# Joining the sums over states to D * xc: accumulating float32 transposes in place of products with an identity

## The chip, the cores and the metric

The kernel runs as one program on the 8 cores of one Trainium2 chip. Each core takes one of the 8 batch items (`x` and `ctx_1024`, 512 tokens by 256 features) and all of the weights; the cores exchange nothing. The metric is device microseconds of the slowest core. Engines are named as in the profile: PE is TensorE's matmul side and PEld its weight load, DVE is VectorE, ACT ScalarE, POOL GpSimd, SP SyncE.

## The reference, cut to what matters

A pre-norm decoder layer: a six times repeated selective state-space block, then an mLSTM cross attention, then a gated feed-forward block. The change lies in the first part, which is also three quarters of the time:

```python
def _mamba_block(u, ...):                      # L = 512 tokens, ED = 512 channels, N = 16 states
    xz = u @ W_in; xs, z = xz[..., :ED], xz[..., ED:]
    xc = silu(causal_conv(xs) + conv_b)
    dt, Bm, Cm = split(xc @ W_x)
    delta = softplus(dt @ W_dt + b_dt)
    dA = exp(delta[..., None] * A)
    dBx = delta[..., None] * Bm[:, :, None, :] * xc[..., None]
    h = scan over tokens of h[t] = dA[t] * h[t-1] + dBx[t]
    y = einsum('blen,bln->ble', h, Cm) + Dp * xc
    return (y * silu(z)) @ W_out
for _ in range(6):
    x = (_mamba_block(rmsnorm(x)) + x) + x
```

## The kernel before

**Tiling and stages.** Each of the six layers is cut into two halves of T = 256 tokens, so there are 12 stages, `s` = 0 to 11. Channels lie on partitions: EC = 4 groups `c` of 128 channels, taken as two pairs `p`. A stage has 16 steps, one for each state `n`; step `m` = 16 * s + n. The code's outer loop variable `w` runs over windows: in window `w` the steps of stage `w` run, beside the back part of stage `w - 1` and the front part of stage `w + 1`. A window has 32 slots `q`, two to a step.

**A step.** POOL writes dx * B_n for all 512 channels into one of six buffers `hb` (L674, one 128x1024 product). ACT writes the decay exp(delta * A) into PSUM (L475). DVE runs the scan in place in `hb`, one instruction for each pair (L753). PE transposes the scanned state to tokens on partitions, for each block `j` of 128 tokens four 128x128 float32 transposes into a PSUM bank of `ht` (L579, three banks). DVE then multiplies by C_n, which is one number for each partition now, and adds into `acc` (L775; L772 for n = 0). For the states 4, 7 and 12 ACT does the multiplication (L492) and POOL the sum, in `acc_p` (L689).

**Halves.** An even stage saves the last column of each state: DVE L761, a 128x4 copy out of `hb`. An odd stage starts from it: DVE L740 makes `carry`, and before the scan of each state DVE L743, the fold, adds a 128x4 column of `carry` to the first column of that step's `hb`. A fold needs that step's POOL product, not the latest one.

**Who waits for whom.** POOL's product of step m goes into the buffer of step m - 6, and so waits until both blocks' transposes of step m - 6 are done (semaphore `h_tr`). It is issued two steps ahead of the scan that uses it. A transposes' call waits for both scans of its step and for the reader of the bank three blocks earlier.

**The back of a stage.** The sums are in two token-major buffers, `acc` (13 states) and `acc_p` (3 states); D * xc is channel-major. They are joined in one PSUM bank for each pair: `skip` piece 0 starts the bank with products of the diagonal `d_diag` with `xc` (L599), piece 1 adds `acc_p` by `join` (L609), and `y_transposes` adds `acc` by `join` again. Then DVE multiplies by the gate (`yg`, L784), PE projects with `w_out` (L627), DVE adds the result to the residual (`res`, L790), and ACT's square, PE's mean (L521), ACT's logarithm and exponential and DVE's L709 begin the next front.

**The order** is written out by hand in tables of slots. In PE's, `skip` piece 0 of both pairs stands in slot 0, piece 1 in slots 1 and 2, `y` of both pairs in slot 3, `o` (the projection) in slot 7, `ms` in slot 9. In every slot PE first issues the transposes that belong to it: slots 2 and 3 hold those of step 16 * s + 0 of the stage that has just begun, so the `acc_p` join of pair 1 stands between its blocks 0 and 1, and the `acc` joins stand behind block 1. On POOL the product of two steps ahead is issued in even slots.

**The join itself.** A float32 product shows in the trace as two MATMUL instructions, a float32 transpose (`pe.transpose`, L579) as one.

Of the kernel before, what the change touches and what calls it, by code (L numbers as in the profile page):

```python
# [11 lines left out]
def build(nc, x, ctx_1024, rms_w, W_in, conv_w, conv_b, W_x, W_dt, b_dt, A_log, Dp, W_out, ln_w, ln_b,  # L12
# [32 lines left out]
    with top:  # L45
# [30 lines left out]
        with mamba:  # L76
# [152 lines left out]
            with ExitStack() as s2:  # L229
# [19 lines left out]
                JB = T // P  # L249
# [106 lines left out]
                def bank(kind, w, i=0):  # L356
                    return fr[:, turns.index((kind, w, i)) % FR]
# [15 lines left out]
                with nc.Block() as block:  # L373
# [140 lines left out]
                    def _(pe):  # L514
# [76 lines left out]
                        def skip(w, p, piece):  # L591

                            s = w - 1
                            if piece == 0:
                                bank_free(pe, "skip", w, p)
                                pe.wait_ge(xc_done, PAIRS * s + p + 1)
                                for i in range(2):
                                    c = 2 * p + i
                                    pe.matmul(bank("skip", w, p)[:, i, :], d_diag[:, c, :], xc[:, s % 2, c, :], start=i == 0, stop=False)  # L599
                            else:  # L600
                                pe.wait_ge(pool_added, (K_POOL - 1) * (s + 1))
                                for j in range(JB):
                                    join(w, p, acc_p[:, j, :], j, False)

                        def join(w, p, part, j, last_part):

                            for i in range(2):
                                c = 2 * p + i
                                last = pe.matmul(bank("skip", w, p)[:, i, j * P:(j + 1) * P], part[:, c * P:(c + 1) * P], ident[:],  # L609
                                                 start=False, stop=last_part and j == JB - 1 and i == 1)  # L610
                            return last

                        def y_transposes(w, p):
                            s = w - 1
                            for j in range(JB):
                                pe.wait_ge(*h_read(N * s + N - 1, j))
                                last = join(w, p, acc[:, s % 2, j, :], j, True)
                            last.then_inc(y_mm, 1)
# [729 lines left out]
```

## Time and profile before

| | |
|---|---|
| device time, 3 runs | 1059.73 us median (1059.46 to 1061.42) |
| profiled execution, span of its slowest core (core 0) | 1062.5 us |
| profiled execution, spans of the 8 cores | 1048.6 to 1062.5 us |
| DVE busy | 921.5 us, 87% |
| PE busy, PEld busy | 770.7 us, 593.6 us |
| ACT busy, POOL busy | 546.0 us, 546.3 us |
| the stages' steps | about 58 to 935 us of the span |
| what follows them (last back, attention, feed-forward) | about 935 to 1062.5 us |

For the profiled execution only its span is given, with no device time of its own; it lies 2.8 us above the median of the runs. The profile is of the slowest core. PEclk is the share of full speed that was granted to TensorE: 1.00 is 2.4 GHz, 0.50 is 1.2 GHz. Times of rows are microseconds from the start of the span; a duration behind a group of instructions is their busy time together.

### The profile page before, as it was taken

How to read it: one execution, taken by the hardware profiler on the slowest of the kernel's cores; microseconds unless marked ns; L12 is line 12 of the kernel's file. 1: busy time of each engine (PE TensorE's matmuls, PEld its weight loads, DVE VectorE, ACT ScalarE, POOL GpSimd, SP SyncE). 2: the span in 40 equal slices, each digit the busy share in tenths (PEclk: the TensorE clock that was granted, in tenths of full speed). 3: DMA queues.
4: the chain of work that ended last, by engine and by line, in shares of the span. 5: the costliest groups of instructions: out<-in, count | busy, mean ns of one | idle time of the engine just before them, and what ended most of it. 6: DMA issues, size and time to landing. Idle time of an engine off the chain costs nothing. (4 is left out here: it accounts for less than half of the span.)

```text
span 1062.5 us, 11934 instructions; the slowest of 8 cores (1048.6 to 1062.5 us)
## 1 busy us (share of the span) xinstructions
PE 770.7 (73%) x3644; PEld 593.6 (56%) x3644; DVE 921.5 (87%) x1254; ACT 546.0 (51%) x1154; POOL 546.3 (51%) x264
## 2 busy tenths in 40 slices
PE   1848668778587787687785876776878766577968
PEld 0636556566575665575655655655657555363435
DVE  4189999999999999989999999999999999955442
ACT  3456546656467465366564564662665544513220
POOL 2095555754745856556647549456566575410000
PEclk9959689798798896887986997977979857566569
DMA  6110200203002002003011002020020110000000
GB/s 143 35 55 1 91 0 2 90 1 90 1 1 90 2 1 90 1 1 91 1 65 26 1 11 80 1 81 0 1 80 1 31 51 0 1 25 1 0 1 20
DMA packets 19330, 33.47 MB, mean 32 GB/s; under 512 B 7362, under 2 KB 12802, under 8 KB 19268
## 3 DMA queue, kind: packets, MB, share of 16 engines
q1 hardware_dynamic: 17392, 32.67, 10.2%
q8 instruction: 30, 0.49, 0.2%
q10 hardware_dynamic: 1876, 0.05, 0.1%
q14 instruction: 32, 0.26, 0.1%
HBM read 31.99 MB, written 0.72 MB: 31 GB/s over the span
## 5 line engine op out<-in xcount | busy, mean ns | idle before, releaser
L674 POOL TENSOR_TENSOR hb<-dx,b_all 128x1024 f32<-128x1024 f32 x192 | 448.9, 2354 | 185.3 <-PE ht L579 148.9
L475 ACT ACTIVATE da<-delta,neg_a 128x256 f32<-128x256 f32 (+1 forms) x768 | 330.6, 467 | 279.8 <-DVE hb L753 279.2
L753 DVE TENSOR_TENSOR_SCAN hb<-da,hb 128x512 f32<-128x512 f32 x384 | 461.1, 1208 | 5.6 <-POOL hb L674 3.9
L579 PE MATMUL ht<-ident,hb 128*128 128x128 f32 x1536 | 278.5, 326 | 174.8 <-DVE hb L753 141.3
L579 PEld LDWEIGHTS ht<-ident,hb 128*128 128x128 f32 x1536 | 218.2, 168 | 228.4 <-DVE hb L753 179.2
L775 DVE SCALAR_TENSOR_TENSOR acc<-ht,c_tok,acc 128x512 f32<-128x512 f32 x288 | 210.1, 730 | 10.6 <-PE ht L579 10.5
L529 PE MATMUL fr<-sq,w_in 128*128 128x256 f32 x384 | 100.8, 409 | 26.0 <-DVE xc L714 19.8
L662 POOL TENSOR_TENSOR dx<-delta,xc 128x512 f32<-128x512 f32 x24 | 30.6, 1275 | 139.1 <-DVE delta L722 139.1
L529 PEld LDWEIGHTS fr<-sq,w_in 128*128 128x128 f32 x384 | 75.0, 206 | 43.2 <-DVE xc L714 24.1
L541 PE MATMUL fr<-xs,conv_diag 128*128 128x256 f32 x384 | 91.0, 379 | 0.0
L689 POOL TENSOR_TENSOR acc_p<-acc_p,scaled 128x1024 f32<-128x1024 f32 x24 | 56.4, 2349 | 53.0 <-ACT scaled L492 53.0
L541 PEld LDWEIGHTS fr<-xs,conv_diag 128*128 128x128 f32 x384 | 69.0, 189 | 8.3
L761 DVE COPY state<-hb 128x4 f32<-128x4 f32 x96 | 73.1, 761 | 0.0
L743 DVE TENSOR_TENSOR hb<-hb,carry 128x4 f32<-128x4 f32 x96 | 57.8, 602 | 0.2
L627 PE MATMUL fr<-yg,w_out 128*128 128x256 f32 x192 | 52.6, 437 | 0.0
L560 PE MATMUL fr<-dbc,w_dt 64*128 64x256 f32 x96 | 40.3, 507 | 14.9 <-DVE g L718 13.9
L627 PEld LDWEIGHTS fr<-yg,w_out 128*128 128x128 f32 x192 | 41.9, 224 | 7.1
L599 PE MATMUL fr<-xc,d_diag 128*128 128x256 f32 x96 | 41.3, 609 | 0.0
L521 PE MATMUL fr<-sq,mean_mat 128*128 128x256 f32 x48 | 15.6, 453 | 29.8 <-ACT sq L404 29.8
L599 PEld LDWEIGHTS fr<-xc,d_diag 128*128 128x128 f32 x96 | 30.1, 328 | 6.5
L492 ACT ACTIVATE scaled<-ht,c_tok 128x512 f32<-128x512 f32 x48 | 32.0, 667 | 0.0
L609 PE MATMUL fr<-ident,acc_p 128*128 128x128 f32 x192 | 31.0, 316 | 0.0
(160 smaller groups left out, 771.9 us busy)
## 6 DMA issues: line engine op xcount, KB each, us to landing
b_all<-b_dram SPq DMA_DIRECT2D x48, 512.0 KB, 6.7
w_in<-in_L_attn_W_in SPq DMA_DIRECT2D x1, 1024.0 KB, 8.1
w_int<-in_L_ffn_w_gate SPq DMA_DIRECT2D x3, 256.0 KB, 7.3
w_int<-in_L_ffn_w_up SPq DMA_DIRECT2D x3, 256.0 KB, 6.9
w_int<-in_L_ffn_w_down SPq DMA_DIRECT2D x3, 256.0 KB, 10.1
x_nat<-in_x SPq DMA_DIRECT2D x1, 512.0 KB, 4.0
w_out<-in_L_attn_W_out SPq DMA_DIRECT2D x1, 512.0 KB, 10.8
v<-in_ctx SPq DMA_DIRECT2D x4, 128.0 KB, 9.3
```

What stands on the lines that cost most here:

```text
L475: last = act.activation(da[:, at % DA, t0, t0:], delta[:, s % 2, c, t0:], ACT.Exp, scale=neg_a[:, c, n:n + 1])
L529: last = pe.matmul(bank(kind, w, p)[:, piece, :], w_in[:, k, at:at + P], u[:, k, :], start=k == 0, stop=k == DC - 1)
L541: pe.matmul(out_, conv_diag[:, c, k, :], xs[:, c, at:at + T], start=k == 0, stop=False)
L579: last = pe.transpose(ht[:, (JB * m + j) % HT, c * P:(c + 1) * P], hb[:, m % HB, c, j * P:(j + 1) * P], ident[:])
L599: pe.matmul(bank("skip", w, p)[:, i, :], d_diag[:, c, :], xc[:, s % 2, c, :], start=i == 0, stop=False)
L627: last = pe.matmul(bank("o", w)[:, k, :], w_out[:, c, k * P:(k + 1) * P], yg[:, c, :], start=c == 0 and k == 0, stop=c == EC - 1 and k == ...
L674: pool.tensor_tensor(hb[:, m % HB], dx[:, s % 2], b_all[:, s % 2, m % N, :].unsqueeze(1).broadcast_to([P, EC, T]), ALU.mult).then_inc(dbx_ ...
L689: pool.tensor_tensor(acc_p[:], acc_p[:], scaled[:, (k - s - 1) % 2], ALU.add).then_inc(pool_added, 1)
L743: dve.tensor_tensor(hb[:, m % HB, :, 0], hb[:, m % HB, :, 0], carry[:, :, n], ALU.add).then_inc(folded, 1)
L753: dve.tensor_tensor_scan(h, flat(da[:, (PAIRS * m + p) % DA]), h, 0.0, ALU.mult, ALU.add).then_inc(scanned, 1)
L761: dve.tensor_copy(state[:, :, n], hb[:, m % HB, :, T - 1]).then_inc(saved, 1)
L775: dve.scalar_tensor_tensor(sum_, h, c, sum_, ALU.mult, ALU.add).then_inc(y_added, 1)
```

## The change

`join` adds a token-major block to a channel-major bank. It did so by a float32 product whose moving operand is the identity; now the same call carries `is_transpose=True`, so the block is passed through as a transpose and accumulated onto the bank. The operands, their order, the number of calls and every semaphore are the same. The products of `d_diag`, which open the bank, are not touched.

```diff
@@ join(w, p, part, j, last_part)
                             for i in range(2):
                                 c = 2 * p + i
                                 last = pe.matmul(bank("skip", w, p)[:, i, j * P:(j + 1) * P], part[:, c * P:(c + 1) * P], ident[:],
-                                                 start=False, stop=last_part and j == JB - 1 and i == 1)
+                                                 start=False, stop=last_part and j == JB - 1 and i == 1, is_transpose=True)
                             return last
```

## Rows read from the trace of the kernel before

**Rows 1.** The page: its first line, and part 1, busy time of each engine.
```profile
span 1062.5 us, 11934 instructions; the slowest of 8 cores (1048.6 to 1062.5 us)
...
PE 770.7 (73%) x3644; PEld 593.6 (56%) x3644; DVE 921.5 (87%) x1254; ACT 546.0 (51%) x1154; POOL 546.3 (51%) x264
```

**Rows 2.** Waits of DVE, whole span: waited for, us in total, times, longest.
```profile
DVE acc L775 <- PE ht L579: 10.5, 9, 2.0
```

**Rows 3.** Groups by line and shape: count, busy us, mean ns, idle before.
```profile
L743 DVE TENSOR_TENSOR hb<-hb,carry 128x4 f32<-128x4 f32 x96 | 57.8, 602 | 0.2
...
L609 PE MATMUL fr<-ident,acc_p 128*128 128x128 f32 x192 | 31.0, 316 | 0.0
...
L609 PE MATMUL fr<-ident,acc 128*128 128x128 f32 x192 | 25.4, 289 | 0.0
```

**Rows 4.** Timeline of core 0, start of stage 1: start, us, engine, line.
```profile
138.12 1.11 PE L579 MATMUL ht<-ident,hb 128*128 128x128 f32 x4 [5.06 <-DVE hb L753]
...
139.03 1.91 PE L609 MATMUL fr<-ident,acc_p 128*128 128x128 f32 x8
...
140.74 0.95 PE L579 MATMUL ht<-ident,hb 128*128 128x128 f32 x4
...
141.52 1.95 PE L609 MATMUL fr<-ident,acc 128*128 128x128 f32 x16
141.60 0.14 DVE L743 TENSOR_TENSOR hb<-hb,carry 128x4 f32<-128x4 f32 x1
...
141.76 2.36 POOL L674 TENSOR_TENSOR hb<-dx,b_all 128x1024 f32<-128x1024 f32 x1 [4.50 <-PE ht L579]
...
143.31 1.04 PE L579 MATMUL ht<-ident,hb 128*128 128x128 f32 x8
...
144.42 2.35 POOL L674 TENSOR_TENSOR hb<-dx,b_all 128x1024 f32<-128x1024 f32 x1 [0.30 <-PE ht L579]
...
145.82 0.98 DVE L743 TENSOR_TENSOR hb<-hb,carry 128x4 f32<-128x4 f32 x1
```

**Rows 5.** L743 alone in six windows, state 3's fold of each odd stage: sum.
```profile
sum 8.50, DVE 7.71; mean DVE 1.28
```

**Rows 6.** Timeline of core 0, start of stage 11, the last odd one.
```profile
878.00 0.14 DVE L743 TENSOR_TENSOR hb<-hb,carry 128x4 f32<-128x4 f32 x1
...
878.28 2.36 POOL L674 TENSOR_TENSOR hb<-dx,b_all 128x1024 f32<-128x1024 f32 x1 [4.62 <-PE ht L579]
```

**Rows 7.** Windows of L627 in stages 1 and 3: PE, PEld busy (count), PEclk, DMA, GB/s.
```profile
148.00:153.50 5.50, 5.31 (x16) 4.10 (x16) 0.69 0.00 0
294.70:298.40 3.70, 3.44 (x16) 2.67 (x15) 1.00 0.00 0
```

**Rows 8.** Timeline of core 0, DVE, behind the projection of stage 1.
```profile
155.15 1.56 DVE L743 TENSOR_TENSOR hb<-hb,carry 128x4 f32<-128x4 f32 x1
```

**Rows 9.** The same place of stage 3.
```profile
303.79 0.69 DVE L709 TENSOR_TENSOR sq<-xT,rstd 128x512 f32<-128x512 f32 x1 [1.45 <-ACT rstd L412]
```

**Rows 10.** Windows: busy (count) of PE, PEld, DVE, ACT, POOL; PEclk, DMA, GB/s.
```profile
110.80:117.50 6.70, 6.38 (x23) 4.46 (x22) 5.80 (x9) 5.24 (x11) 0.00 (x0) 0.50 0.87 300
117.60:120.90 3.30, 1.28 (x8) 0.94 (x8) 3.27 (x6) 1.29 (x5) 2.53 (x2) 1.00 0.00 0
...
144.40:148.20 3.80, 1.25 (x9) 1.05 (x10) 3.80 (x6) 0.91 (x3) 2.35 (x1) 1.00 0.00 0
```

**Rows 11.** Timeline of PE ahead of the rise at 117.5 us.
```profile
113.56 3.62 PE L579 MATMUL ht<-ident,hb 128*128 128x128 f32 x16
```

**Rows 12.** Timeline of core 0, the last back part.
```profile
940.17 2.31 PE L609 MATMUL fr<-ident,acc_p 128*128 128x128 f32 x16
...
942.30 2.31 PE L609 MATMUL fr<-ident,acc 128*128 128x128 f32 x16
943.58 0.69 DVE L784 TENSOR_TENSOR yg<-fr,g 128x512 f32<-128x512 f32 x1 [5.82 <-PE fr L609]
...
944.43 4.44 PE L627 MATMUL fr<-yg,w_out 128*128 128x256 f32 x16
```

## The prediction

> **What bounds the kernel now.** I read the page first: DVE is busy 87% of the span, no other engine over 73% [rows 1]. In the stages DVE is the clock: its waits come next, and in the whole span it waited for a transpose of PE 10.5 us in 9 pieces [rows 2]; none of the nine lies near a join. So PE's own time is worth almost nothing there. The groups by line say what DVE's time is made of, and one row is odd: the fold L743, 128x4 elements, takes 602 ns in the mean [rows 3]. The timeline explains it: the fold at 141.60 took 0.14 us with POOL idle, the one at 145.82 took 0.98 us and ended at 146.80, when POOL's product, which had begun at 144.42, ended (146.77) [rows 4]. A fold that arrives while POOL's L674 runs is held to its end; one that has begun is not. So what decides is when PE's transposes release POOL.
>
> **What the change removes.** There are 12 stages x 2 pairs x 2 blocks x 2 channel groups x 2 sources = 192 join calls, and L609 has 192 + 192 = 384 MATMULs [rows 3], two for each call. L579's transposes show one for each call. Start to start, 8 of L609 took 140.74 - 139.03 = 1.71 us, 0.21 each, at half clock; 16 took 143.31 - 141.52 = 1.79 us, 0.11 each, at full; four transposes from 140.74 to 141.52 took 0.78, 0.20 each, across the rise [rows 4]. An accumulating transpose is not in the trace. From below I take one instruction of that length, the price of L579's; from above two, the price of today and no change. I take the lower: operands, shapes and bank are those of its nearest row but for the accumulation. A join call then falls from 0.43 to 0.21 us at half clock, from 0.22 to 0.11 at full: some 29 us of PE's 770.7 go, 2 to 3 us for each stage.
>
> **Even stages.** The windows behind an odd stage have their POOL products back to back, DVE waits for no transpose there, and PE stands idle within microseconds of the joins: 0, with DVE as cover. If that cover were gone it would be the 2 to 3 us of a stage.
>
> **Odd stages, the fold of state 2 (a loss).** PE's order is: block 0's transposes of state 0 (138.12), four `acc_p` joins, block 1's transposes (140.74), eight `acc` joins, the transposes of state 1 (143.31). POOL's L674 at 141.76 waits for those of 140.74, 4.50 us long, and starts 0.16 us behind the fold of state 2 (141.60) [rows 4]. The four joins at half clock give back 4 x 0.213 = 0.85 us. L674 then starts at 140.91, ahead of the fold, and ends at 140.91 + 2.36 = 143.27. The fold, whose time depends on DVE alone, is held from 141.60 to there: 1.67 us in place of 0.14, +1.53. In the last odd stage L674 is 0.28 us behind its fold (878.00, 878.28) [rows 6]: 878.28 - 0.85 + 2.36 - 878.00 - 0.14 = +1.65. The four stages between lie at 0.14 to 0.28 us. Six times makes +9.6. At full clock the joins give back 0.45 us, still more than 0.28, and the loss would be larger.
>
> **The fold of state 3 (a gain).** It is held today in all six odd stages: 7.71 us together [rows 5], against 6 x 0.14. The L674 that holds it (144.42) waits for the transposes of state 1, which wait behind the `acc` joins. Now block 1 of these waits for DVE's L772 behind the delayed fold: fold ends 143.3, L772 0.74, four transposes 0.44, start delay 0.1, so L674 runs from 144.6 to 147.0, and the fold comes at 145.82 + 1.53 = 147.35, free. -7.71 + 0.84 = -6.9. Behind it are the scans, `yg` and everything later of DVE, which move by the net of the two: +2.7 for six stages (+0.7 where the old hold was short, +0.1 where it was 1.70).
>
> **TensorE's clock (a loss).** PE's work between the joins and the projection thins out: eight MATMULs fewer and state 1's blocks pulled apart, with about 3 us of idle in place of 2 ahead of state 2's. In stage 1 a stretch of 1.25 us busy in 3.80 was followed by a fall from 1.00 [rows 10], and the projection took 5.31 us at a mean of 0.69; in stage 3 the clock held and it took 3.44 (15 or 16 instructions a stretch) [rows 7]. On core 0 it falls so in two of six odd stages; I expect nearly all six. What that costs DVE: the fold of state 5 is then held for 1.56 us [rows 8], but where it isn't, DVE waits 1.45 us for the norm's chain at L709 [rows 9], so the two are nearly the same time and a fall of today's kind is free. A fall that begins earlier also slows state 2's block 1 (four instructions, +0.4 us), which delays one more L674 onto the fold of state 4, some +0.3, and the projection by up to 0.4 beyond what is free. I take +0.35 for each odd stage, +2.1; bounds 0 and 0.3 + 0.4, which is +4.2.
>
> The Trainium skill, "TensorE: Matmul & The Clock Gate", Part 4 (PE-mode transpose), says more than that: the full clock doesn't engage for transpose mode, as it doesn't count as busy in the same way. Here the trace speaks against it: ahead of 117.5 PE did 16 transposes and nothing else for 3.6 us at 0.50 [rows 11], and the clock stood at 1.00 behind them [rows 10]. By the row the joins still hold the clock while they run back to back, and the sum stands; by the rule it is the third rival.
>
> **The last back part (a gain).** Here nothing hides PE: DVE waits 5.82 us for the joins. 32 MATMULs run from 940.17 to 944.43, 0.133 each, and `yg` of pair 0 needs the first 24 [rows 12]. With transposes it needs 12: 12 x 0.133 = 1.6 us sooner. Pair 1 needs four more, ready before DVE is free, and the projection follows `yg`. -1.6. What is late next is the projection itself (4.44 us), unchanged.
>
> **The sum** is made against the profiled execution: 1062.5 + 9.6 - 6.9 + 2.1 - 1.6 = 1065.7. That execution's span lies 2.8 us above the runs' median, so I put +3.2 on 1059.73: **1063.0 us**.
>
> **The rivals.**
> - *The hold of state 2 doesn't happen, faster.* It decides by 0.14 to 0.28 us [rows 4, 6]: if POOL starts later than the fold, as it does if the joins save under 0.14 us, or if the engine that asked first in some other way keeps its turn, the +9.6 falls away and the gain of state 3 stays: -6.9 - 1.6 = -8.5, 1051.2; with half of the stages, -3.7. For it: the margin is small, and the cores differ in it. Against: the gain of the joins, 0.45 to 0.85, is larger than every margin. 0.22.
> - *The form isn't cheaper.* Two instructions still, or one of twice the length: 1059.7. Only the accumulation speaks for it; L579's rows speak against. 0.07.
> - *The clock stays at half through joins and projection.* Sixteen instructions of twice 3.44 / 16 = 0.43 us make 6.9 us; the residual has 5.3 us of room behind the projection's start where 5.31 was still free [rows 7], so +1.6 and +0.4 more for the transposes ahead, six times, 12; in the last back part the joins save 0.8 and the projection loses 2.4, +1.6 in place of -1.6. With +2.7: about 1076. Rows 11 against it. 0.06.
> - *The clock costs nothing more.* +9.6 - 6.9 - 1.6 = +1.1, 1060.8, which is no difference. 0.15.
>
> The likeliest, as summed, has 0.50 and by itself 1061 to 1067: its clock term from 0 to 4.2, and TensorE's clock in the attention part, whose lengths differ between cores by far more than these terms (spans 1048.6 to 1062.5, [rows 1]), moves the slowest core by a microsecond or two.
>
> **Range and chances.** A measurement of this kernel tells 0.2%, 2.1 us, from no change. The range holds the likeliest and the no-change cases whole and half of the first rival, and leaves the third out: 1052.5 to 1068.5. Faster: the first rival 0.22 and a tail of the others 0.05, 0.27. Within 0.2%: 0.07, 0.07 of the case at 1060.8 that has 0.15, and 0.04 of the likeliest's low end: 0.18. Slower: 0.55.
>
> **What would show it.** L609 with 192 MATMULs in place of 384, 0.11 and 0.21 us apart. In odd stages, the fold of state 2 at 1.6 to 1.8 us and that of state 3 at 0.14; L743's busy time 57.8 + 2.7 + the holds of state 4 and 5, some 63 to 67. More L627 stretches at a mean clock near 0.7. The wait of `yg` in the last back part at 4.2 in place of 5.8. I am wrong if state 2's folds stay at 0.14, or if the stages' later waits (L775, L718) go with the clock and take or give more than 2 us together.

## The result and the profile after

The changed kernel takes 1063.66 us in the median of 10 runs (1062.03 to 1065.31), the kernel before 1060.13 us (1059.19 to 1061.83) beside it: ratio 1.0031, 95% interval 1.0019 to 1.0043. It is 3.5 us slower, where 3.3 were forecast.

The page of the changed kernel, its first line and part 1, to be laid beside [rows 1]:

```profile
span 1061.1 us, 11550 instructions; the slowest of 8 cores (1050.7 to 1061.1 us)
...
PE 752.9 (71%) x3452; PEld 576.3 (54%) x3452; DVE 931.1 (88%) x1254; ACT 547.8 (52%) x1154; POOL 546.3 (51%) x264
```

The slowest core is core 1 here. Against core 0 of before PE has 192 MATMULs fewer and 17.8 us less busy time; DVE has the same 1254 instructions and 9.6 us more. The span of this one execution lies 1.4 us under that of before though the runs are 3.5 us longer. Spans of single executions don't compare well: core 0 of before was the slowest by what follows its stages (113.5 us from the last residual sum L790 to the end, the other cores 102.6 to 111.0), and core 1 here by its stages (885.5 us, the others 876.5 to 883.5). Core 0, the one shown before, is read below, where its stages can be laid beside the rows.

Groups of core 0 by line and shape (count, busy us, mean ns, idle before), to [rows 3]:

```profile
L743 DVE TENSOR_TENSOR hb<-hb,carry 128x4 f32<-128x4 f32 x96 | 67.0, 698 | 0.2
...
L609 PE MATMUL fr<-ident,acc_p 128*128 128x128 f32 x96 | 17.5, 316 | 0.0
...
L609 PE MATMUL fr<-ident,acc 128*128 128x128 f32 x96 | 15.8, 320 | 0.0
```

Each join is one MATMUL now. The mean of one, 316 and 320 ns, is no smaller than before (316 and 289): the gain is in the count, not in the duration. And the fold L743, which the edit doesn't touch, went from 57.8 to 67.0 us.

The timeline of core 0 at the start of stage 1 (start, us, engine, line), to [rows 4]:

```profile
140.48 1.06 PE L609 MATMUL fr<-ident,acc_p 128*128 128x128 f32 x4
...
141.34 1.06 PE L579 MATMUL ht<-ident,hb 128*128 128x128 f32 x4
...
142.19 1.92 PE L609 MATMUL fr<-ident,acc 128*128 128x128 f32 x8
142.48 2.35 POOL L674 TENSOR_TENSOR hb<-dx,b_all 128x1024 f32<-128x1024 f32 x1 [3.77 <-PE ht L579]
143.05 1.80 DVE L743 TENSOR_TENSOR hb<-hb,carry 128x4 f32<-128x4 f32 x1
...
145.66 0.63 PE L579 MATMUL ht<-ident,hb 128*128 128x128 f32 x4 [1.12 <-DVE acc L772]
146.37 2.35 POOL L674 TENSOR_TENSOR hb<-dx,b_all 128x1024 f32<-128x1024 f32 x1 [1.54 <-PE ht L579]
...
148.93 0.14 DVE L743 TENSOR_TENSOR hb<-hb,carry 128x4 f32<-128x4 f32 x1
```

The four `acc_p` joins take 141.34 - 140.48 = 0.86 us in place of 1.71. POOL's L674 (142.48) is now 0.57 us ahead of the fold of state 2 (143.05), where it was 0.16 behind it, and the fold ends when L674 does, at 143.05 + 1.80 = 144.85 and 142.48 + 2.35 = 144.83. The fold of state 3 (148.93) is free: the second L674 waited for a transposes' call that itself waited for DVE's L772, and ended at 146.37 + 2.35 = 148.72.

The same two folds in six windows each on core 0, first the last two windows and the sum for state 2, then the sum for state 3, to [rows 5]:

```profile
737.10:739.20 2.10, 1.80 (x1) 0.81 0.00 0
883.20:885.30 2.10, 1.81 (x1) 0.65 0.00 0
sum 12.70, DVE 10.81; mean DVE 1.80
```

```profile
sum 3.00, DVE 0.90; mean DVE 0.15
```

State 2: 6 x 0.14 = 0.84 became 10.81, +9.97. State 3: 7.71 became 0.90, -6.8. The same two durations stand in all odd stages of all eight cores, 1.79 to 1.81 and 0.13 to 0.22.

Behind the joins TensorE's clock falls. Windows of core 0 (busy and count of PE, PEld, DVE, ACT, POOL, then PEclk), to [rows 10]:

```profile
139.60:143.10 3.50, 3.50 (x17) 3.50 (x18) 3.50 (x5) 1.70 (x4) 0.62 (x1) 0.50 0.00 0
143.20:146.40 3.20, 1.97 (x13) 1.52 (x11) 3.20 (x3) 0.85 (x2) 1.66 (x2) 0.88 0.00 0
147.00:149.80 2.80, 0.73 (x4) 0.72 (x4) 2.80 (x6) 1.30 (x4) 1.72 (x1) 0.57 0.00 0
150.00:153.20 3.20, 3.20 (x11) 2.75 (x11) 3.20 (x5) 0.87 (x2) 2.02 (x1) 0.50 0.00 0
```

PE did only transposes from 139.6 to 143.1, without idle, at 0.50, and the clock rose behind them; in the thin stretch that follows it fell, and the projection runs into 0.50. On core 0 the projections of stages 1 and 3 take 5.29 us (mean clock 0.68) and 4.57 (0.79), where they took 5.31 and 3.44 [rows 7]. Over all eight cores 19 of the 48 projections in odd stages ran at a mean clock below 1 before; now all 48 do, at 0.63 to 0.83.

DVE's waits on core 0 (waited for, us, times, longest):

```profile
DVE sq L709 <- ACT rstd L412: 9.7, 7, 3.8
DVE g L718 <- ACT g L430: 8.4, 7, 1.6
DVE acc L775 <- PE ht L579: 7.5, 9, 2.2
DVE xT L790 <- PE fr L627: 4.9, 5, 3.3
```

Before they were 13.5, 7.0, 10.5 [rows 2] and 3.6. The last back part, to [rows 12]:

```profile
947.11 1.04 PE L609 MATMUL fr<-ident,acc_p 128*128 128x128 f32 x8
947.98 1.04 PE L609 MATMUL fr<-ident,acc 128*128 128x128 f32 x8
948.62 1.29 DVE L784 TENSOR_TENSOR yg<-fr,g 128x512 f32<-128x512 f32 x2 [2.96 <-PE fr L609]
```

The wait of `yg` is 2.96 us in place of 5.82, with MATMULs 0.109 apart at a clock of 1.00, where they were 0.133 apart at 0.81.

### The profile page after: what moved, and what is told of

It is laid out like the page before. It is cut to its first block and busy times, and to the rows that moved or that the text cites. A ratio compares the mean times of both kernels' runs of the same rounds, so it can differ in the third digit from the quotient of the medians.

```text
span 1061.1 us, 11550 instructions; the slowest of 8 cores (1050.7 to 1061.1 us)
## 1 busy us (share of the span) xinstructions
PE 752.9 (71%) x3452; PEld 576.3 (54%) x3452; DVE 931.1 (88%) x1254; ACT 547.8 (52%) x1154; POOL 546.3 (51%) x264
## 5 line engine op out<-in xcount | busy, mean ns | idle before, releaser
L674 POOL TENSOR_TENSOR hb<-dx,b_all 128x1024 f32<-128x1024 f32 x192 | 448.9, 2354 | 191.0 <-PE ht L579 153.7
L753 DVE TENSOR_TENSOR_SCAN hb<-da,hb 128x512 f32<-128x512 f32 x384 | 462.0, 1211 | 5.6 <-POOL hb L674 3.9
L579 PE MATMUL ht<-ident,hb 128*128 128x128 f32 x1536 | 287.6, 334 | 194.5 <-DVE hb L753 155.9
L579 PEld LDWEIGHTS ht<-ident,hb 128*128 128x128 f32 x1536 | 223.7, 172 | 250.3 <-DVE hb L753 196.4
L775 DVE SCALAR_TENSOR_TENSOR acc<-ht,c_tok,acc 128x512 f32<-128x512 f32 x288 | 210.9, 733 | 9.8 <-PE ht L579 9.6
L529 PE MATMUL fr<-sq,w_in 128*128 128x256 f32 x384 | 98.2, 402 | 26.5 <-DVE xc L714 19.9
L689 POOL TENSOR_TENSOR acc_p<-acc_p,scaled 128x1024 f32<-128x1024 f32 x24 | 56.4, 2351 | 53.5 <-ACT scaled L492 53.5
L761 DVE COPY state<-hb 128x4 f32<-128x4 f32 x96 | 73.7, 767 | 0.0
L743 DVE TENSOR_TENSOR hb<-hb,carry 128x4 f32<-128x4 f32 x96 | 67.3, 701 | 0.2
L627 PE MATMUL fr<-yg,w_out 128*128 128x256 f32 x192 | 59.0, 475 | 0.4 <-DVE yg L784 0.4
L560 PE MATMUL fr<-dbc,w_dt 64*128 64x256 f32 x96 | 43.1, 538 | 14.8 <-DVE g L718 13.6
L627 PEld LDWEIGHTS fr<-yg,w_out 128*128 128x128 f32 x192 | 47.7, 256 | 9.4 <-DVE yg L784 0.6
L560 PEld LDWEIGHTS fr<-dbc,w_dt 64*128 64x128 f32 x96 | 17.8, 231 | 23.6 <-DVE g L718 16.6
```

Of the source, the lines that this page charges most:

```text
L529: last = pe.matmul(bank(kind, w, p)[:, piece, :], w_in[:, k, at:at + P], u[:, k, :], start=k == 0, stop=k == DC - 1)
L560: pe.matmul(out_, w_dt[:, at:at + P], dbc[0:R, :], start=True, stop=False)
L579: last = pe.transpose(ht[:, (JB * m + j) % HT, c * P:(c + 1) * P], hb[:, m % HB, c, j * P:(j + 1) * P], ident[:])
L627: last = pe.matmul(bank("o", w)[:, k, :], w_out[:, c, k * P:(k + 1) * P], yg[:, c, :], start=c == 0 and k == 0, stop=c == EC - 1 and k == ...
L674: pool.tensor_tensor(hb[:, m % HB], dx[:, s % 2], b_all[:, s % 2, m % N, :].unsqueeze(1).broadcast_to([P, EC, T]), ALU.mult).then_inc(dbx_ ...
L743: dve.tensor_tensor(hb[:, m % HB, :, 0], hb[:, m % HB, :, 0], carry[:, :, n], ALU.add).then_inc(folded, 1)
```

## The experiments

Twelve kernels ran, four at a time on one chip beside the kernel before. On the chips of the first four and of the second four the kernel before itself spread over 19 and 22 us, so those intervals are wide; there the lines of the profile carry the argument, and a time counts only where its interval settles it. The third chip was quiet. Edits are against the changed kernel unless said otherwise.

### Which joins

Joins of `acc_p` alone, then of `acc` alone:

```diff
-  start=False, stop=..., is_transpose=True)
+  start=False, stop=..., is_transpose=not last_part)    # acc_p alone
+  start=False, stop=..., is_transpose=last_part)        # acc alone
```

> Only the joins of acc_p are transposes, those of acc stay products. Theory (POOL's L674 now starts ahead of the fold of state 2 and holds it): the four joins that stand between the blocks of state 0 are of this kind, so the hold comes back whole. Fold of state 2 at 1.80 us in all odd stages as in the changed kernel, fold of state 3 at 0.14, and against the kernel before +9.6 - 6.9 + about 1.5 for the clock - 1.1 in the last back part = +3 us, ratio 1.003. Rival (what counts is how much work PE sheds, through its clock or otherwise): half the joins, half the effect, +1.7 us, ratio 1.0016, and folds of state 2 that are no longer than half of 1.80 in the mean.

Measured: ratio 1.0059, interval 1.0029 to 1.0089. Timeline of core 0, stage 1:

```profile
142.17 2.35 POOL L674 TENSOR_TENSOR hb<-dx,b_all 128x1024 f32<-128x1024 f32 x1 [3.77 <-PE ht L579]
142.75 1.80 DVE L743 TENSOR_TENSOR hb<-hb,carry 128x4 f32<-128x4 f32 x1
```

> Only the joins of acc are transposes, those of acc_p stay products. Theory: the first L674 of the odd stages starts behind the fold of state 2 as before (fold 0.14 us); the second follows the first without its idle 0.3 to 0.9 us, so the fold of state 3 is held for 0.3 to 0.9 less, -3.2 us for six stages; the last back part -0.5; the clock up to +1. Sum -3 us, ratio 0.997: the same number of joins as in the run of acc_p alone, and the other sign. Rival (PE's shed work as such, or the clock): +1.7 us, ratio 1.0016.

Measured: ratio 1.0012, interval 0.9982 to 1.0043. The same place:

```profile
142.03 0.14 DVE L743 TENSOR_TENSOR hb<-hb,carry 128x4 f32<-128x4 f32 x1
142.31 4.82 POOL L674 TENSOR_TENSOR hb<-dx,b_all 128x1024 f32<-128x1024 f32 x2 [4.62 <-PE ht L579]
146.25 0.91 DVE L743 TENSOR_TENSOR hb<-hb,carry 128x4 f32<-128x4 f32 x1
```

Half the joins with the whole hold of state 2, the other half with none on core 0 and one in the 48 odd stages of the eight cores: POOL started 0.58 us ahead of the fold in the one and 0.28 behind it in the other. So the hold doesn't go by how much work PE sheds, but by which joins shed it. The medians, 1074.12 and 1067.02 on one chip, lie 7 us apart, where the theory had 6 and the rival none. But the second was to be 3 us faster than the kernel before and came out at 1.0012, close to the rival's 1.0016: the time of this run doesn't bear the theory out. Its trace has a shorter fold of state 3 (5.0 us in six stages in the mean of the cores, where the kernel before had 8.0 on another chip), but also 10.5 us of L709 in place of 8.3 and longer waits of DVE.

### Putting the time back

```diff
+                            if m // N % 2 and m % N == 0 and j == 1:
+                                for _ in range(4):
+                                    pe.transpose(ht[:, (JB * m + j) % HT, 0:P], ident[:], ident[:])
                             for c in range(EC):   # the transposes of block j
```

> The changed kernel, and in each odd stage four more transposes of the identity, which nobody reads, into the bank of ht just ahead of block 1 of state 0: they put back the 0.85 us that the acc_p joins gave. Theory: L674 starts behind the fold of state 2 again (0.14 us), the fold of state 3 is held for 0.65 to 0.9, and the last back part keeps its gain: -3.2 - 1.6 + 1 = about -4 us against the kernel before, some 7 less than the changed kernel, though PE does 24 instructions more than that one. Rival (a clock that fell for want of work): four instructions a stage change little, +3 us as the changed kernel.

Measured: ratio 1.0004, interval 0.9969 to 1.0040; the kernel's median was 1065.76, 1 us under that of `acc` alone and 8 under that of `acc_p` alone. Core 0, stage 1, with line numbers three higher:

```profile
142.66 0.14 DVE L746 TENSOR_TENSOR hb<-hb,carry 128x4 f32<-128x4 f32 x1
142.94 4.66 POOL L677 TENSOR_TENSOR hb<-dx,b_all 128x1024 f32<-128x1024 f32 x2 [4.62 <-PE ht L582]
146.88 0.74 DVE L746 TENSOR_TENSOR hb<-hb,carry 128x4 f32<-128x4 f32 x1
```

Work for nobody, at the right place, frees the fold. In 5 of the 48 odd stages of the eight cores the hold came back, and then at 2.27 to 2.29 us: a margin of 0.28 us is thin. In this run a product that began up to 0.05 us ahead of the fold still left it free, and one that began 0.08 us ahead held it. The 4 us under the kernel before that were expected are not shown.

### Windows behind odd stages only

```diff
-  start=False, stop=..., is_transpose=True)
+  start=False, stop=..., is_transpose=w % 2 == 0)
```

> Joins are transposes only in the windows with an even number, that is behind odd stages, the last back part among them; in the windows of odd stages they stay products. Theory: nothing changes in the stages (folds as before, 57.8 us of L743), and the last back part gives 1.6 to 2.9 us: ratio 0.998. Rival (the loss lies in every window, as the clock falls there too): half of it, +1.7 us, ratio 1.0016.

Measured: ratio 0.9984, interval 0.9948 to 1.0019: the value of the theory, but the interval holds the rival's too. The `yg` wait of the last back part on core 0 was 3.1 us in place of 5.8. L743's busy time there was 62.7, not 57.8: state 5 took 2.3 us more in the six stages, and in one stage the fold of state 2 was held, for 2.29 us, with products in the joins ahead of it. The folds were not quite as before, then.

### Moving the fold out of the way

The fold of state 2 directly behind that of state 1:

```diff
                                     if p == 1 and w % HALVES and (m + 1) % N:
-                                        fold(m + 1)
+                                        if m % N == 0:
+                                            for n in range(2):
+                                                fold(m + 1 + n)
+                                        elif m % N >= 2:
+                                            fold(m + 1)
```

> The changed kernel, DVE's fold of state 2 issued directly behind that of state 1 instead of two scans later: POOL is idle there and the buffer has long been written. Theory (the hold of that fold is the loss): the fold takes 0.14 us, the second L674 ends before the fold of state 3, so both holds are gone: -6.9 - 1.6 to 2.9 in the last back part + 1 for the clock = -8 us against the kernel before, 11 less than the changed kernel. Rival (the clock or anything on PE is the loss): PE's instructions are the same, so as the changed kernel, +3 us.

> The changed kernel with the fold of state 2 early, again, on this chip: ratio 0.993 as in its first run, for comparison with the other three.

Measured: ratio 0.9937, interval 0.9904 to 0.9970, and again on the quiet chip 0.9973, interval 0.9961 to 0.9984 (1057.36 us). The 0.993 of the first chip didn't repeat: the gain over the kernel before is 2.4 us on the quiet chip, not 7. On core 0, stage 1 of the first run:

```profile
139.01 0.22 DVE L743 TENSOR_TENSOR hb<-hb,carry 128x4 f32<-128x4 f32 x2
...
146.84 0.64 DVE L743 TENSOR_TENSOR hb<-hb,carry 128x4 f32<-128x4 f32 x1
```

The folds of states 1 and 2 take 0.22 us together, and that of state 3 is held for part of a product. L743 has 52.8 us in all. The changed kernel as it is ran on the same chip:

> The changed kernel as it is, on this chip, for comparison with the three others: +3.5 us, ratio 1.003, by both theories.

Measured: ratio 0.9995, interval 0.9963 to 1.0026. That misses 1.003 and can't be told from no change; the 10 runs at the top are the better measure. Its median was 1062.75 us, that of the early fold 1057.56: with not one PE instruction changed the fold's place is worth 5 us on this chip, and 6 by the quiet one (1063.66 to 1057.36, across two chips), where 11 were expected. The other 5, from the trace of the run on the quiet chip beside that of the changed kernel: in the mean of eight cores the folds of the odd stages, the first of each left out and overlaps counted once, fell from 46.6 to 34.3 us, and DVE's waits there rose from 9.2 to 14.9, mostly at L709 and L775.

### More folds early, and where their gain went

With `range(5)` and `m % N >= 5` the folds of states 2 to 5 all stand behind that of state 1, in the changed kernel and in the kernel before:

> The changed kernel, the folds of states 2 to 5 all issued behind that of state 1, while POOL is idle. Theory: as the run with the fold of state 2 alone, and the holds of states 4 and 5 (2.2 and 7.4 us together) gone too; that of state 5 lies mostly beside the wait for the norm at L709, so of these some 2 to 3 us are seen: -10 us against the kernel before. If the hold of state 5 is not hidden, -15. Rival: +3.

> The kernel before, products in the joins, and the folds of states 2 to 5 behind that of state 1. Theory: fold of state 3 loses its hold, -7 us, that of state 5 another 0 to 1: -7.5 against the kernel before. With the run of the changed kernel and the same folds this gives what the transposes are worth once no fold is in their way: 1.6 to 2.9 us from the last back part, less the clock. Rival (transposes are a loss in themselves): the changed kernel with early folds is slower than this one by 3 us.

Measured: 1.0001 (0.9974 to 1.0027) and 1.0004 (0.9974 to 1.0033). Both missed by 7 to 10 us. In the changed kernel with these folds, on core 0, the groups:

```profile
L743 DVE TENSOR_TENSOR hb<-hb,carry 128x4 f32<-128x4 f32 x96 | 47.6, 517 | 0.2
...
L709 DVE TENSOR_TENSOR sq<-xT,rstd 128x512 f32<-128x512 f32 x12 | 16.9, 1412 | 15.3 <-ACT rstd L412 15.3
```

In the changed kernel L743 has 67.0 us and L709 8.3, with 9.7 idle ahead of it. 19.4 us left the folds; 8.6 came back as a longer L709, 5.6 as its wait, 3.8 as waits for ACT's decays and 4.9 as waits of L775 for PE. L709 reads two operands from SBUF, as the folds do, and is now the one that POOL catches:

```profile
159.49 2.85 DVE L709 TENSOR_TENSOR sq<-xT,rstd 128x512 f32<-128x512 f32 x1 [1.13 <-ACT rstd L412]
```

L674 had begun at 159.45. In the kernel before with these folds L709 has 10.5 us on core 0 and 15.8 idle ahead of it. There it was held once on two of the cores and never on the other six; what took the gain back was waiting: in the mean of eight cores the folds of the odd stages lost 8.6 us, and DVE's waits there grew by 8.7 (12.9 to 21.6, on two chips).

### Keeping TensorE busy

```diff
+                            if m // N % 2 and m % N == 2 and j == 0:
+                                before = JB * m + j - HT
+                                pe.wait_ge(*h_read(before // JB, before % JB))
+                                for _ in range(12):
+                                    pe.transpose(ht[:, (JB * m + j) % HT, 0:P], ident[:], ident[:])
```

> The changed kernel, and in each odd stage 12 more transposes of the identity, which nobody reads, into a free bank of ht in PE's idle stretch ahead of state 2's block 0. They touch nothing on POOL's and DVE's path (the hold of state 2 stays at 1.80 us). Theory (the rest of the loss is TensorE's clock, which falls there): the fold of state 4 back from 0.35 to 0.14 and that of state 5 from 1.3 towards 0.6 in the mean, no wait at L790, -2 us against the changed kernel, +1.3 against the kernel before. Rival (the clock falls whatever PE does there, or it costs DVE nothing): as the changed kernel.

Measured: ratio 1.0154, interval 1.0131 to 1.0176, 1076.57 us: both theories missed, by 15 and 13 us. The edit did what it should to the clock. On core 0, stage 1, the window shows the projection at full clock, as 46 of the 48 in odd stages of the eight cores are; and the timeline behind it, with lines five higher, shows the price:

```profile
149.20:153.10 3.90, 3.90 (x22) 3.44 (x21) 3.90 (x7) 1.70 (x4) 2.36 (x1) 1.00 0.00 0
```

```profile
158.19 2.34 POOL L679 TENSOR_TENSOR hb<-dx,b_all 128x1024 f32<-128x1024 f32 x1 [1.91 <-PE ht L584]
...
158.23 2.85 DVE L714 TENSOR_TENSOR sq<-xT,rstd 128x512 f32<-128x512 f32 x1 [1.05 <-ACT rstd L412]
```

The fold of state 5 loses its hold (1.4 us in the six stages of core 0 in place of 8.4; that of state 4 has 2.8 in place of 2.2, and L743 in all 61.5 in place of 67.0). The products of POOL behind the projection start earlier, and L709 (L714 here), 0.04 us behind one, is held to its end: 14.8 us for its 12 in place of 8.3, and 15.1 idle ahead of them in place of 9.7. In the mean of eight cores the odd stages are 10 us longer. What takes the rest, 3 us of even stages, wasn't traced.

### A better version

States 10 and 15 are held in every kernel so far, by POOL's sum L689 and by the first products of the next stage:

```diff
+                EARLY = (2, 10, 15)
                                     if p == 1 and w % HALVES and (m + 1) % N:
-                                        fold(m + 1)
+                                        if (m + 1) % N not in EARLY:
+                                            fold(m + 1)
+                                        if (m + 2) % N in EARLY:
+                                            fold(m + 2)
```

> The changed kernel, with the folds of states 2, 10 and 15 each issued directly behind the fold ahead of it. Those of 10 and 15 are held for 1.56 and 1.67 us in each odd stage by POOL's sum L689 and by the first products. If DVE alone sets the time there, -2.9 x 6 = -17 us more than with the fold of state 2 alone. The runs with the folds of states 3 to 5 early showed that such a gain can come back as a longer L709 and as waits for ACT and PE: rival, most of it comes back, and the time is that of the fold of state 2 alone. I expect half, -8 us more, ratio 0.986.

> The kernel before, products in the joins, with the same folds of 2, 10 and 15 early. Theory: its fold of state 3 is still held (7.8 us in six stages) and the last back part is longer, so it is some 8 us slower than the changed kernel with the same folds: ratio 0.993 or so against the kernel before. Rival (transposes are no gain once the folds are out of the way): equal to the other.

Measured: the changed kernel with these folds 1040.81 us, ratio 0.9816 (0.9803 to 0.9829); the kernel before with them 1052.52 us, 0.9923 (0.9910 to 0.9937). Groups of core 0, of the one and of the other (lines one higher):

```profile
L744 DVE TENSOR_TENSOR hb<-hb,carry 128x4 f32<-128x4 f32 x96 | 37.0, 401 | 0.2
...
L710 DVE TENSOR_TENSOR sq<-xT,rstd 128x512 f32<-128x512 f32 x12 | 8.3, 691 | 11.3 <-ACT rstd L413 11.3
```

```profile
L744 DVE TENSOR_TENSOR hb<-hb,carry 128x4 f32<-128x4 f32 x96 | 41.1, 443 | 0.2
...
L710 DVE TENSOR_TENSOR sq<-xT,rstd 128x512 f32<-128x512 f32 x12 | 10.5, 872 | 14.2 <-ACT rstd L413 14.2
```

The first is 16.6 us faster than with the fold of state 2 alone (1057.36), where 8 were expected and 17 if every hold that is gone counts whole: the holds of 10 and 15 stand nowhere near the norm's chain, and their gain stays. But it is a net figure: in the mean of eight cores the odd stages are 22.4 us shorter than with the fold of state 2 alone and the even ones 6.5 longer, as the copies L761 there are held longer (81.4 us in place of 73.3).

With the folds in these places the transposes are worth 11.7 us (1052.52 - 1040.81); with the folds where they were they cost 3.5. In the mean of the cores the fold of state 3 gives 7.5 of the 11.7 (9.9 and 2.4 us), but those of states 4 and 5 take 4.3 back (3.2 and 7.5), so all folds together give 3.7. L709 gives 3.0 by its length and 3.0 by its wait, the waits at the scans and at L775 1.6 each, the last back part 1.2, and L790's wait takes 2.3.

## Why the prediction was right, and where it missed

**What a join costs: right.** One MATMUL for a call, 0.213 and 0.109 us apart, as L579's. PE's busy time fell by 22.3 us on core 0 (770.7 to 748.5) and not by 29. The joins themselves have 23.1 us less (56.4 to 33.3), and L579 and L627 have 9.3 and 5.5 more, L627 at the lower clock of the stages.

**State 2: right, a little small.** +9.97 on core 0 for +9.6. The step set L674's start from the old one, 0.69 us ahead of the fold in stage 1; it comes 0.57 to 0.58 us ahead in every odd stage of all cores, so the fold is held for longer. The runs with one kind of join each, with the four idle transposes and with the early fold show the cause of the hold from both sides.

**State 3: right.** -6.8 for -6.9, and for the reason given: L772 delays block 1.

**Even stages: right.** In the mean of eight cores they took 469.3 us before and 469.7 after.

**The clock: the size fits on core 0, the reading isn't borne out.** That the clock would fall in nearly all odd stages came true. The step said that this fall is a loss of 2.1 us. On core 0 the folds of state 4 went from 0.78 to 2.21 us and those of state 5 from 3.64 to 8.36; L790's wait rose by 1.3 and L718's by 1.4; L709's fell by 3.8 and L775's by 3.0: together +2.1. In the mean of eight cores the same six come to +1.1, so the fit on core 0 is in part luck. And they are what changed, not what the clock alone did: the experiment that held the clock up took 13 us more, not 2 less. The hold of state 5 stands where DVE would wait for the norm anyhow, and where it was gone POOL's next product caught L709. L775 and L718, the waits that the prediction named as a sign of being wrong, moved by -3.0 and +1.4, together within its 2 us. The fall of the clock was seen as forecast; that it costs anything on the whole isn't shown, and taking it away by that means costs far more.

**The rule on the clock.** Ahead of the run it was the third rival, at 1076 us. The clock rose behind 3.5 us of transposes alone (139.60:143.10), and no projection was at half clock throughout: the lowest mean of one was 0.63. That the full clock doesn't engage for transposes, as the Trainium skill has it in "TensorE: Matmul & The Clock Gate", Part 4, the trace of the changed kernel doesn't bear out.

**The last back part: right in kind, too small.** -2.9 of `yg`'s wait on core 0 for -1.6: the count was right, but the joins ran at 1.00 and not at 0.81 as on core 0 before, and that part is the luck of an execution: six of the eight cores ran the last projection at 1.00 before too. In the mean of eight cores, from the last scan to the residual, 12.8 us became 11.2, which is the 1.6.

**The sum.** In the mean of eight cores of the two profiled executions the stages took 3.9 us more (876.1 to 880.0), the last back part 1.6 less, and the rest 0.2 more: 2.5 in all. The runs say 3.5 for the slowest core, and 3.3 were forecast. That the last two agree so closely is in part luck: the clock's term is not borne out as a cost, and how far the attention part adds to the time of the slowest core stays open; from the residual on it took core 0 113.5 us before and 105.6 after, with code that is the same.

**A rule that would have found the next victim.** The prediction spoke of folds alone. The Trainium skill's page "SBUF — State Buffer", section "Who interferes with whom", says that a DVE instruction with two SBUF inputs contends with a GpSimd instruction that reads SBUF, that one with at most one doesn't unless it runs in a two-port mode, and that the order of issue decides who is blocked. The traces agree: L743 and L709 are held to the end of POOL's product, 1.80 and 2.85 us, while the scan L753, whose decay comes from PSUM, never took over 1.23 us in any run.

One more line is held, in every kernel here, and no experiment moved it. In the kernel before, core 0:

```profile
L761 DVE COPY state<-hb 128x4 f32<-128x4 f32 x96 | 73.1, 761 | 0.0
```

It is the copy of the even stages. It reads one operand from SBUF and takes 0.13 us when POOL is idle, but 44 of the 96 take 0.44 to 2.27 us, each to within 0.04 us of the end of a product of POOL. That is some 60 us of holds, more than the folds have. In which mode these copies run no row shows, and what moving them would be worth is untested.

## What to carry to other kernels

An engine with slack can still set the time by what it releases. Ask what starts sooner when it gets faster, and which instruction of the bounding engine is within that distance behind: here 0.85 us saved on PE moved POOL's product past a fold that had been 0.14 to 0.28 us ahead on core 0. Where two engines hold each other off, list every instruction of the bounding one that can be held, with its margin, and move the instruction rather than the engine's work: with three folds moved out of its way the same change is worth 11.7 us. A hold just ahead of a wait can be free, and removing it can be dear; with those of states 10 and 15, far from any wait, 17.4 us of folds went and the kernel became 16.6 us faster.

## What the runs showed that I had not expected

A 128x512 DVE instruction of 0.69 us took 2.85 when POOL's product of 2.34 had begun 0.04 us ahead of it, and this happened, in three to four of its 12 instructions in the mean of the cores, when either the folds of the changed kernel ahead of it or TensorE's clock no longer delayed things. Twelve idle transposes in each odd stage, by the 0.109 and 0.213 us of one 1.3 to 2.6 us of an otherwise idle engine, cost 13 us of 1064.
